# Output projection of a scan block: by tokens, or by channel rows with turns behind it

## The edit

The projection is computed with the small weights wo0 and wo1 loaded and 512 tokens of y streamed, into channel rows of banks 0 to 3, one block at a time. ScalarE copies each block to a buffer in SBUF, reordering its tokens, and after the last block TensorE turns the buffer to token rows in the banks where VectorE adds it. The turns of the next image stand between the last four blocks instead of ahead of the projection, and ScalarE's copies of them likewise. The z products of the second half use banks 4 to 7 alone.

```diff
--- before.py
+++ after.py
@@ -121,7 +121,7 @@
     scan_done=UNITS, p_done=UNITS, y_summed=UNITS, c_loaded=TILES * C_TILE, b_loaded=TILES * B_TILE,
     carried=K * (NTS - 1) * U // 2, y_taken=2 * TILES,
     lmean=8, lcent=16, lsq=16, lvar=8, lrstd=8, lnorm=16, z_ready=16, z_act=16, gated=16,
-    oproj=G, x1_ready=G, ln_step=20, ln_sq=4, ln_log=4, ln_rstd=4, gn_log=1, gn_rstd=1, llog=8, ones_ready=1,
+    oproj=NT, ot_copied=NT, ot_ready=G, x1_ready=G, ln_step=20, ln_sq=4, ln_log=4, ln_rstd=4, gn_log=1, gn_rstd=1, llog=8, ones_ready=1,
     gram=1, tt_ready=G, tt_copied=G,
     small_ready=4, small_copied=5, aproj=G, x2_ready=G, q8_ready=2, qb_ready=2, ft_ready=G,
     ft_copied=G, h_ready=24, h_rounded=24, h_relu=24, h8_ready=24, f2_ready=8, f_rounded=8,
@@ -228,6 +228,7 @@
         o16 = y1[:, ow:ow + 4 * C].bitcast(FP16).rearrange("p (a n) -> p a n", a=2)
         o16b = y1[:, ow + 4 * C:ow + 8 * C].bitcast(FP16).rearrange("p (a n) -> p a n", a=2)
         in_out = hf[:, 13 * TS:17 * TS].rearrange("p (r t) -> p r t", t=T)
+        ot = hf[0:C, 13 * TS:17 * TS]
         yout = y0[:, 0:J * C].rearrange("p (j c) -> p j c", c=C)
 
         w_in = xa[0:C, 0:2 * P]
@@ -296,6 +297,8 @@
         z_act = sem("z_act")
         gated = sem("gated")
         oproj = sem("oproj")
+        ot_copied = sem("ot_copied")
+        ot_ready = sem("ot_ready")
         x1_ready = sem("x1_ready")
         ln_step = sem("ln_step")
         ln_sq = sem("ln_sq")
@@ -480,8 +483,13 @@
             def to_channel_rows(m):
 
 
-                pe.wait_ge(x_loaded, m * PER["x_loaded"] + 16)
                 for g in range(G):
+                    to_channel_rows_of(m, g)
+
+            def to_channel_rows_of(m, g):
+
+                    if g == 0:
+                        pe.wait_ge(x_loaded, m * PER["x_loaded"] + 16)
                     if g >= 4:
                         pe.wait_ge(xn_raw, m * PER["xn_raw"] + g - 3)
                     for jj in range(4):
@@ -655,26 +663,34 @@
                         if r < 8:
                             pe.wait_ge(lnorm, b * PER["lnorm"] + 2 * r + 2)
                         else:
-                            pe.wait_ge(z_act, b * PER["z_act"] + r - 7)
-                        pe.matmul(ps[0:n, r % 8, :], wz[:, t * P:t * P + n], interior(c),
+                            pe.wait_ge(z_act, b * PER["z_act"] + r - 3)
+                        pe.matmul(ps[0:n, r if r < 8 else 4 + r % 4, :], wz[:, t * P:t * P + n], interior(c),
                                   start=True, stop=True).then_inc(z_ready, 1)
 
-                pe.wait_ge(z_act, b * PER["z_act"] + 16)
-                if more:
-                    to_channel_rows(b + 1)
-                pe.wait_ge(gated, b * PER["gated"] + 16)
+                for c in range(NT):
+                    cols = slice(c * T, (c + 1) * T)
+                    pe.wait_ge(gated, b * PER["gated"] + 2 * c + 2)
+                    if c >= 4:
+                        pe.wait_ge(ot_copied, b * PER["ot_copied"] + c - 3)
+                    pe.matmul(ps[0:C, c % 4, :], wo0[:, :], y0[:, cols], start=True, stop=False)
+                    pe.matmul(ps[0:C, c % 4, :], wo1[:, :], y1[0:DH, cols], start=False, stop=True)\
+                        .then_inc(oproj, 1)
+                    if more and c >= 4:
+                        if c == 4:
+                            pe.wait_ge(z_act, b * PER["z_act"] + 16)
+                            pe.sem_inc(passed, 1)
+                        to_channel_rows_of(b + 1, 2 * c - 8)
+                        to_channel_rows_of(b + 1, 2 * c - 7)
+                pe.wait_ge(ot_copied, b * PER["ot_copied"] + NT)
                 for g in range(G):
-                    if g == 4:
-                        if more:
-                            group_stats(b + 1)
+                    if g == 4 and more:
+                        group_stats(b + 1)
                     if g >= 4:
                         pe.wait_ge(x1_ready, b * PER["x1_ready"] + g - 3)
                     for jj in range(4):
-                        o = ps[:, g % 4, jj * C:(jj + 1) * C]
-                        pe.matmul(o, by_token(y0[:, :])[:, 4 * g + jj, :], wo0[:, :], start=True, stop=False)
-                        m = pe.matmul(o, by_token(y1[0:DH, :])[:, 4 * g + jj, :], wo1[:, :],
-                                      start=False, stop=True)
-                    m.then_inc(oproj, 1)
+                        j = 4 * g + jj
+                        m = pe.transpose(ps[:, g % 4, jj * C:(jj + 1) * C], ot[:, j * P:(j + 1) * P], ident[0:C, 0:C])
+                    m.then_inc(ot_ready, 1)
                 if more:
                     conv(b + 1, range(0, 3))
 
@@ -772,9 +788,9 @@
             act.activation(a_neg[:, :, :], a_neg[:, :, :], ACT.Exp).then_inc(a_exp, 1)
             act.wait_ge(setup, N_SETUP)
 
-            def take_channel_rows(m):
-
-                for g in range(G):
+            def take_channel_rows(m, groups):
+
+                for g in groups:
                     act.wait_ge(gn_stats, m * PER["gn_stats"] + g + 1)
                     dst = xn[:, 1:1 + HH, 1:1 + WW].rearrange("c h (a j) -> c h a j", j=J)
                     src = ps[0:C, 4 + g % 4, :].rearrange("c (j h a) -> c j h a", j=4, a=2)
@@ -803,7 +819,7 @@
                     act.activation((xb if t else xa)[:, c * T:(c + 1) * T], bank(4 + r % 3), ACT.Silu,
                                    bias=conv_b[:, t:t + 1]).then_inc(conv_act, 1)
 
-            take_channel_rows(0)
+            take_channel_rows(0, range(G))
             group_rstd(0)
             copy_in(0, range(1))
             for r in range(16):
@@ -926,7 +942,8 @@
                     cols = slice(c * T, (c + 1) * T)
                     for t, zbuf, n in ((0, xa, P), (1, xb, DH)):
                         act.wait_ge(z_ready, b * PER["z_ready"] + 2 * c + t + 1)
-                        act.activation(zbuf[0:n, cols], ps[0:n, (2 * c + t) % 8, :], ACT.Silu)\
+                        r = 2 * c + t
+                        act.activation(zbuf[0:n, cols], ps[0:n, r if r < 8 else 4 + r % 4, :], ACT.Silu)\
                             .then_inc(z_act, 1)
 
                 def normed(n):
@@ -940,8 +957,13 @@
                     act.wait_ge(ln_log, b * PER["ln_log"] + n + 1)
                     act.activation(lnst[:, 3, js], lnst[:, 2, js], ACT.Exp, scale=-0.5).then_inc(ln_rstd, 1)
 
-                if more:
-                    take_channel_rows(b + 1)
+                for c in range(NT):
+                    act.wait_ge(oproj, b * PER["oproj"] + c + 1)
+                    n = P // NT
+                    act.copy(ot.rearrange("c (j p) -> c j p", p=P)[:, :, c * n:(c + 1) * n],
+                             ps[0:C, c % 4, :].rearrange("c (p j) -> c j p", j=J)).then_inc(ot_copied, 1)
+                    if more and c >= 4:
+                        take_channel_rows(b + 1, range(2 * c - 8, 2 * c - 6))
                 act.preload_act_table_set("natural_log_exp_and_others")
                 if more:
                     group_rstd(b + 1)
@@ -1216,7 +1238,7 @@
 
                 def add_out_proj(groups):
                     for g in groups:
-                        dve.wait_ge(oproj, b * PER["oproj"] + g + 1)
+                        dve.wait_ge(ot_ready, b * PER["ot_ready"] + g + 1)
                         xs = xtok[:, 4 * g:4 * g + 4, :]
                         dve.tensor_tensor(xs, xs, tokens(ps[:, g % 4, 0:4 * C]), ALU.add)\
                             .then_inc(x1_ready, 1)
```

## The computation

```python
# layer 0, after the scans; y is (B, H, W, 192), x is (8, 64, 64, 96)
y = (y - mu) * lax.rsqrt(var + 1e-05) * ln_g + ln_b
y = y * jax.nn.silu(z)
return jnp.einsum('bhwd,cd->bhwc', y, out_proj_w)      # 192 -> 96
...
x = x + _L0_conv_ref(_gn(x), ...)      # _gn: group norm of the image
# layer 1
t = t + _L1_attn_ref(_ln_t(t), ...)    # needs k^T v over all tokens: the Gram matrix
t = t + _L1_ffn_ref(_ln_t(t), ...)
```

## The kernel as it stood

| | before |
|---|---|
| time, median of 3 | 12741.79 us |
| the profiled execution: time, span | 12850.68 us, 12848.9 us |
| granted TensorE clock, mean | 0.911 of full |
| PE busy | 10807.1 us (84%) |
| PEld busy (weight loads) | 3865.5 us (30%) |
| DVE busy | 11451.3 us (89%) |
| ACT busy | 5598.9 us (44%) |
| POOL busy | 9690.5 us (75%) |

### Its profile

How to read it: one execution, slowest core, us unless ns; L and a number is a source line. 1 busy time by engine, 2 the same in 40 slices (tenths; PEclk the granted TensorE clock), 3 DMA queues, 4 the chain that set the end, 5 groups by cost and what they waited for, 6 DMA issues and landing times.

```text
span 12848.9 us, 105732 instructions
## 1 busy us (share of the span) xinstructions
PE 10807.1 (84%) x26416; PEld 3865.5 (30%) x26416; DVE 11451.3 (89%) x7742; ACT 5598.9 (44%) x6947; POOL 9690.5 (75%) x4292
## 2 busy tenths in 40 slices
PE   6888878889788897888878889788887888988887
PEld 2222332224222233222422224222242222432223
DVE  7999789997899958999789995899979999599995
ACT  3444344443444434444344443444434444344442
POOL 4999559994699936999379992699937999279992
PEclk8999889998899978999889997899988999789996
DMA  3666336663466624666256662466625666156661
GB/s 110 196 196 195 119 121 195 198 191 103 140 196 197 196 79 135 197 198 193 86 155 194 197 194 68 146 195 194 194 78 162 195 198 196 56 159 197 199 197 55
DMA packets 587170, 2078.51 MB, mean 162 GB/s; under 512 B 86860, under 2 KB 87404, under 8 KB 583334
## 3 DMA queue, kind: packets, MB, share of 16 engines
q1 hardware_dynamic: 586502, 2071.12, 53.0%
HBM read 2041.42 MB, written 29.36 MB: 161 GB/s over the span
## 4 chain that ended last, share of the span: by engine, by line
issue 29%; PE 26%; DVE 24%; POOL 13%; ACT 5%; DMA 2%; DVEq 1%; SPq 0%; POOLq 0%; ACTq 0%
DVE work L1169 16%; POOL work L1362 9%; PE ps L587 5%; ACT ps L856 3%; DVE ps L1151 3%; PE ps L513 3%; POOL work L1372 3%; PE ps L585 2%; PE ps L572 2%; DMA work<-bc 2%; PE ps L659 1%; PE ps L535 1%; PE ps L538 1%; PE ps L675 1%; PE ps L674 1%
## 5 line engine op out<-in xcount | busy, mean ns | idle before, releaser
L1362 POOL TENSOR_TENSOR work<-work 128x1024 f32<-128x1024 f32 x3072 | 7170.1, 2356 | 835.5 <-DVE work L1169 827.6
L1169 DVE TENSOR_TENSOR_SCAN work<-work,carry,ps 128x1024 f32<-128x1024 f32 x1728 | 3975.1, 2329 | 0.0
L585 PE MATMUL ps<-work,ident 128*128 128x512 f32 x8192 | 3943.0, 615 | 8.1 <-ACT y L875 8.1
L572 PE MATMUL ps<-stack,sel_b 96*128 96x512 bf16 x4608 | 1491.5, 408 | 1681.7 <-DVE work L1169 1643.1
L1151 DVE TENSOR_TENSOR ps<-both,ps 128x1024 f32<-128x1024 f32 x2304 | 2754.5, 1216 | 108.8 <-PE ps L572 94.3
L860 ACT ACTIVATE work<-both,a_neg 128x1024 f32<-128x1024 f32 x2304 | 2554.6, 1140 | 264.3 <-DVE work L1169 233.3
L585 PEld LDWEIGHTS ps<-work,ident 128*128 128x128 f32 x8192 | 1632.1, 199 | 1668.0 <-issue 1376.2
L856 ACT ACTIVATE ps<-both,a_neg 128x1024 f32<-128x1024 f32 x768 | 858.6, 1118 | 2861.3 <-DVE work L1169 2861.3
L587 PE MATMUL ps<-work,fold 128*64 128x512 f32 x4096 | 2027.3, 630 | 36.7 <-ACT y L875 33.7
L1372 POOL TENSOR_TENSOR work<-both,work 128x1024 f32<-128x1024 f32 x768 | 1805.9, 2351 | 7.0 <-issue 6.2
L1395 POOL CAST work<-work 128x512 fp8e5<-128x512 f16 x192 | 116.6, 645 | 1883.6 <-DVE work L1304 1879.2
(11 more groups left out here) (155 smaller groups left out, 8110.2 us busy)
## 6 DMA issues: line engine op xcount, KB each, us to landing
work<-bc SPq DMA_DIRECT2D x2560, 512.0 KB, 4.3
work<-bc SPq DMA_DIRECT2D x2560, 256.0 KB, 5.1
bc<-proj SPq DMA_DIRECT2D x128, 128.0 KB, 4.6
both<-in_x SPq DMA_DIRECT2D x8, 1536.0 KB, 9.6
work<-in_x SPq DMA_DIRECT2D x8, 1536.0 KB, 6.5
out<-y SPq DMA_DIRECT2D x8, 1536.0 KB, 5.1
y<-in_conv_w SPq DMA_DIRECT2D x1, 864.0 KB
sel_b<-in_sel_b SPq DMA_DIRECT2D x1, 576.0 KB
```

What stands on the lines that cost most here:

```text
L572: m = pe.matmul(bank(2 * x_pair(u) + q), sel_b[:, u, :], stack[0:96, tile.s % 2, q * T:(q + 1) * T], start=True, stop=True)
L585: m = pe.matmul(bank(YB + q), ident[:, :], p, start=(u == 0), stop=(u == U0 - 1))
L1169: dve.tensor_tensor_scan(scan_order(h[:, u % HR, :], tile.k), scan_order(decay, tile.k), scan_order(new, tile.k), 0.0 if tile.first else c ...
L1362: pool.tensor_tensor(c_, h[:, u % HR, :], c_, ALU.mult).then_inc(p_done, 1)
```

## On the chip

Faster: a run takes 1.1% less time than it did.

The changed kernel took 12683.97 us (median of 20 runs), the kernel before 12821.26 us in 20 runs, the earlier three among them. The ratio is 0.9891, 95% interval [0.9866, 0.9916]: about 1.1% or 140 us faster.

The account below looks back on a forecast made before the run. The prediction took TensorE to bound gate to Gram matrix, then VectorE's chain; seven images gaining about 6 us each and the last about none made 42 us of 12742. It predicted 12695 us, 8 in 10 between 12620 and 12780.

Parts of the forecast that it names:

- no change beyond 0.5%: Whole kernel: time within 0.5% of before, chance 0.54; faster by over 0.5% had 0.38, slower 0.08.
- its own sum: Whole kernel: seven images gain about 6 us each, the last about none, 42 us of 12742.
- That TensorE set the time before, and VectorE's chain would after: Gate to Gram matrix: TensorE sets the time; after the change VectorE's chain remains, 26 us without three projection waits.
- That the old projection lost little to the half clock, as its pace was that of the weight loads: Old projection by tokens, 64 products in 44.5 us: weight loads set its pace, so low clock cost it little.
- The gain at full clock: Image at full clock: Gram matrix starts near 1589.5 instead of 1602, 12.5 us less.
- That an image whose z products ran at half clock gains nothing: Image at half clock: stage ends near 1609 against some 1608 before, so no gain.
- the forecast's picture: New projection wholly at half clock: its 512-column blocks take 34 us instead of 17, turns 10.
- Half of the images at half clock: Clock across images: not full in most; taken half and half, seven images gain about 6 us each.
- The last image, forecast to gain about nothing: Last image: no convolution to hide, normalization moves out from under the projection; gain about none.

## Looking back

### Why the forecast got the direction right and the size too small

The forecast was 12695 us against 12742 before, with no change beyond 0.5% as the likeliest case; its own sum, 42 us less, gives 12700. Measured were 12683.97 us against 12821.26 in the runs beside it, ratio 0.9891 [0.9866, 0.9916]. The gain was three times the forecast one. That the time came within 11 us all the same is luck: the kernel before took 80 us more in 20 runs than in the three that the forecast started from.

**The main cause, as measured.** The stretch from the end of the z products to the Gram matrix went from about 68 us to 49 us in an image. Before, TensorE loaded y as weights for 64 narrow products. Two records of these (one product) followed the last two in 0.60 us, and in image 1 the granted clock fell 3.4 us into them from full (2.4 GHz) to half, where it was 0.68 us; they took 44.5 us. With wo loaded and 512 columns streamed, the eight blocks take 16.4 us, the turns back 1.5 and 2.6, and the clock stays at full through the blocks. Runs with one thing changed split it. With the blocks cut into 64 products of 128 columns, wo still loaded, the stretch was 57.3 us at a full clock and two records followed in 0.39 us: 8 us come from the width, and 11 from the rest of the change. With the next image's turns put back ahead of the projection it was 52.1 us, and the kernel 0.9879 [0.9833, 0.9925] of before: the interleaving is 3 us at full clock, and not what the gain rests on; nor were the turns ahead of the old projection what its clock fell for, since it stayed at full here. With y loaded as consecutive tokens in the old form (tokens out of order) it was still 64 to 66 us: at full clock two records took 0.39 us instead of 0.60, but at half, which came after the first nine products of image 1, 0.68 with or without the stride. With wo widened to 128 columns on top of that, the clock held for the first half of the products at 0.42 us, and the stretch was 61 to 62 us. So the old form had two costs, the strided loads and the half clock, and taking away one left most of the other.

**That TensorE set the time before, and VectorE's chain would after:** right. From the fourth sum to the Gram matrix the changed kernel took 25.7 us; 26 were forecast from the old chain less its three waits.

**That the old projection lost little to the half clock, as its pace was that of the weight loads:** right for the loads as they were (two took 0.51 us at either clock, and two records 0.68 us at half against 0.60). It holds for no faster load: consecutive ones took 0.30 us at full clock and 0.50 at half.

**The gain at full clock, forecast as 12.5 us:** mis-sized. It was 19.6 us in this stretch of image 1. The first four sums were done 23.2 us after the end of z, not 30. The blocks were 16.4 us as against 17 forecast; the next image's turns were given 7.5 us with waits on ScalarE and took 3.5 with none, since two groups fit behind each block while ScalarE copies the last two; the final copy, given 1.5 us, was hidden behind the last two groups of those turns. Some 2 us an image are then lost again, which the forecast lacked: the Gram matrix now starts where the clock is partly at half (granted 0.65 in image 1) and takes 8.2 to 8.6 us instead of 5.7.

**That an image whose z products ran at half clock gains nothing:** wrong for blocks of 512 columns, as far as seen. The step took the half clock as lasting through the whole new projection, and set its end at 1609 on the scale of image 1. With the reordering of tokens moved from ScalarE's copy into the turns back, z was at half in two images; there the clock came back 22.8 and 29.1 us after the last z product had begun, and the stretch was 59.3 and 62.2 us, against 68.0 before: 6 to 9 us gained. With the turns put back ahead of the projection the clock came back 5.2 and 5.3 us after that product had begun, and two such images took 52.5 us. With 128-column products the forecast's picture did come: in the one such image the half clock outlasted the projection, and the stretch took 78.4 us, longer than before.

**Half of the images at half clock:** too dark. The forecast read a clock of 0.65 in the old projection as something that the new one would meet. It was the old projection's own doing: in the trace before, the clock fell 3.3 to 4.5 us after it began in each of the seven images. Ahead of it z was at half in three of these seven, not in most. In the profiled run of the changed kernel all seven images went through z and the blocks at full; in the eight traces of this study z was at half in 11 of 56 images with a next one.

**The last image, forecast to gain about nothing:** off by some 5 us. The clock is at half there, a block takes 3.9 us, and the stretch still goes from 59.4 to 54.8 us. The part behind it went from 72.5 to 77.4, but it took 77.2 to 77.6 in three runs with the old projection too, with the clock back at full and then fallen once more, so that is not the change's.

**Whole-run sums.** The two profiled runs differ by 234 us, but 133 us of that lie ahead of the changed code, in layer norm and z: 107 to 108 us long in three images of the run before, 63 in all seven of the run after. Each such image adds 44 us, which makes a good part of the spread of either kernel's runs. Not all of it: the fastest run of the changed kernel, 12555.4 us, is 61 us below the profiled one, which had no such image but the last, and no trace shows where. The changed stretch less what is given back behind it is 137.8 - 17.8 = 120 us, 0.94%, within the measured interval.

**Clock and page.** The Trainium skill, page "TensorE: Matmul & The Clock Gate", section "Part 1: The HAM clock gate", says that the default state is the throttled one and that sustained activity releases it, and section "Why this matters for your kernels" advises against idle gaps between bursts. The traces agree in part: the fall at layer norm came 0.3 to 2.1 us after a product that had waited 1.95 us, but in 45 of 56 images the clock stayed at full behind the same wait. They differ in that it then stayed at half for 95 to 99 us in three images of the run before, and in its last image TensorE was recorded as busy for 38.00 of 38.00 us at 0.50; and in that the old projection of image 1 lost the full clock and ran at half while busy 42.3 of 43 us. Here a busy engine was no sign of a full clock.

The same skill, page "SBUF — State Buffer", section "Door 1: The DMA port swizzle", says that SBUF reads pay for each step to a new line of 16 bytes. The old projection's loads at a step of 128 bytes took 0.51 us for two, the consecutive ones 0.30 at full clock, which agrees; at half clock they took 0.51 and 0.50. For the turns back it was 0.11 against 0.08 us a record, which cost nothing on the path.

### What to carry to other kernels

Where one operand of a projection is a small fixed weight and the other a long activation, load the small one and stream the long one, even if the result then needs turning: here 16.4 us plus 4.1 us of turns replaced 44.5 us. Before pricing a change of TensorE's work, see whether the low clock in the old stage comes from that stage's own instructions, because then it can leave with them. And when a clock falls or not by chance in an unchanged stage, compare the stretch you changed, image by image, and not two profiled totals.

### What the runs showed that I had not expected

The old form's clock fell 3.3 to 4.5 us after its start with 96 columns streamed per load at a pace of 0.60 or 0.39 us for two records, and with 128 columns at 0.63; with 128 columns at 0.42 it held for 14 us or a little more, and with wo as weights, 128 columns at 0.39, it held throughout. What of a product counts is left open; no run changed the loads alone at a fixed pace.

After a fall at layer norm the clock stayed at half through the rest of it and z in all such images, and in the eight with turns of the next image right behind z it returned 5.2 to 5.8 us after the last z product had begun. With the turns behind the fifth block of 512 columns it returned 2.3 and 8.6 us after the first of them (they start 20.5 us after the last z product does), and in the last image, which has no such turns, not before the projection was over. But in the image at half with 128-column products it returned only 25.2 us after the first of the turns, when all eight groups of them were done. That turns bring the clock back is a reading that fits ten of these eleven images; no run tried turns by themselves. The page on TensorE named above says in "Part 4: PE-mode transpose" that the full clock does not engage for its transpose mode; in eight images here the clock rose to full while TensorE ran turns alone, which does not bear that out.

ScalarE's copy that reorders a 96 x 512 block took 0.58 us, the same as the straight copy with the reordering moved into the turns.
